# An attention kernel: maxima sent in two transfers, their transpose one step earlier, and the value matmuls of a step in two blocks, one per head

**Profile.** The page is one execution under the profiler, slowest core; times in us unless marked ns, Lnnn a source line. Parts: engine busy times, 40 slices in busy tenths (PEclk is TensorE's granted clock), DMA queues, the critical chain, the costliest instruction groups (busy, mean ns, idle before and its releaser), DMA issues.

```text
span 1098.6 us, 17146 instructions
## 1 busy us (share of the span) xinstructions
PE 930.2 (85%) x5035; PEld 395.1 (36%) x5036; DVE 764.1 (70%) x996; ACT 629.9 (57%) x1251; POOL 155.1 (14%) x530
## 2 busy tenths in 40 slices
PE   7999888878888788888888888888888888888998
PEld 5666533333332233333233332333233332322465
DVE  4777776676776777777767777776777767773365
ACT  3655316566665666666666656665566655667542
POOL 5333210000000000000000000000000101112130
PEclk8999868898888998888889888988898878899999
DMA  3243200000000000000000000000000000000011
GB/s 85 68 131 90 96 20 19 17 23 20 23 22 17 23 23 22 19 20 21 20 18 21 22 20 19 21 21 20 20 21 20 20 20 21 2 2 2 10 29 38
DMA packets 32082, 31.60 MB, mean 29 GB/s; under 512 B 11824, under 2 KB 24880, under 8 KB 32048
## 3 DMA queue, kind: packets, MB, share of 16 engines
q1 hardware_dynamic: 31360, 30.59, 9.3%
q10 hardware_dynamic: 688, 0.59, 0.2%
HBM read 21.73 MB, written 8.39 MB: 27 GB/s over the span
## 4 chain that ended last, share of the span: by engine, by line
PE 62%; SPq 12%; issue 8%; ACT 7%; DMA 5%; DVE 5%; DVEq 0%; POOL 0%; ACTq 0%
PE bank L973 21%; PE bank L961 20%; SPq L329 12%; ACT probs L596 6%; DMA q_op<-m_rows 5%; PE wide L926 4%; PE wide L861 4%; PE bank L872 4%; PE wide L862 4%; DVE o_s L763 2%; DVE m_neg L742 2%; PE bank L897 1%; PE bank L886 1%; PE bank L887 1%; DVE m_rows L755 1%
## 5 line engine op out<-in xcount | busy, mean ns | idle before, releaser
L742 DVE TENSOR_REDUCE m_neg<-wide 128x1 f32<-128x1024 f32 x512 | 607.0, 1213 | 239.3 <-PE wide L926 232.9
L596 ACT ACTIVATE probs<-bank 128x512 f32<-128x512 f32 x1024 | 533.6, 601 | 357.8 <-PE bank L961 357.5
L961 PE MATMUL bank<-q_op,k_op 64*128 64x512 f32 x1024 | 414.1, 496 | 114.6 <-DMA q_op<-m_rows 95.4
L926 PE MATMUL wide<-k_op,q_op 60*128 60x512 f32 x1024 | 438.5, 515 | 5.7 <-DVE m_neg L742 5.6
L961 PEld LDWEIGHTS bank<-q_op,k_op 64*128 64x128 f32 x1024 | 191.3, 209 | 462.7 <-ACT probs L596 271.2
L973 PE MATMUL bank<-probs,v 128*32 128x512 f32 x2048 | 311.6, 684 | 33.1 <-DVE o_s L763 30.1
L926 PEld LDWEIGHTS wide<-k_op,q_op 60*128 60x128 f32 x1024 | 191.5, 212 | 38.6 <-DVE m_neg L742 23.2
L973 PEld LDWEIGHTS bank<-probs,v 128*32 128x32 f32 x2048 | 43.0, 113 | 112.2 <-ACT probs L596 90.8
L659 DVE SCALAR_TENSOR_TENSOR gated<-th,wide 128x512 f32<-128x512 f32 x48 | 32.6, 679 | 50.6 <-ACT th L544 50.3
L444 POOL COPY v<-v_all 128x72 f32 (+1 forms) x32 | 8.1, 253 | 371.6 <-PE bank L973 371.6
L544 ACT ACTIVATE th<-wide 128x512 f32<-128x512 f32 x48 | 28.6, 595 | 47.0 <-PE wide L862 46.9
(11 more groups left out here) (87 smaller groups left out, 410.2 us busy)
## 6 DMA issues: line engine op xcount, KB each, us to landing
q_op<-q_spill SPq DMA_DIRECT2D x64, 128.0 KB
k_op<-k_spill SPq DMA_DIRECT2D x128, 64.0 KB
q_spill<-q_p SPq DMA_DIRECT2D x8, 512.0 KB, 3.7
q_op<-m_rows SPq DMA_DIRECT2D x256, 4.0 KB
x_n<-x SPq DMA_DIRECT2D x8, 256.0 KB, 3.0
x_r<-x SPq DMA_DIRECT2D x8, 256.0 KB, 3.4
k_spill<-k_p SPq DMA_DIRECT2D x8, 256.0 KB, 4.1
out<-out_c SPq DMA_DIRECT2D x8, 256.0 KB, 2.3
```

Of the source, the lines that this page charges most:

```text
L596: act.activation(probs[:, i % 2, g, 4 * half:4 * half + 4, :].rearrange("p t s -> p (t s)"), t_b[(4 * i + q) % 3][:, :], ACT.Exp, scale=SM ...
L742: dve.tensor_reduce(m_neg[:, par, g, st:st + 1], wide[g][:, :], AX.X, ALU.max, negate=True).then_inc(a_used, 1)
L926: i = mm(wide[g][:, 512 * half:512 * half + 512], q_op[rows, slot, P * st:P * st + P], k_op[rows, slot, 512 * half:512 * half + 512], star ...
L961: mm(t_b[idx % 3][:, :], k_op[rows, u, P * i:P * i + P], q_op[rows, u, 512 * half:512 * half + 512], start=True, stop=True).then_inc(t_rea ...
```

**Starting point.**

| what | before |
|---|---|
| time, median of 3 (lowest to highest) | 1099.62 us (1099.53 to 1100.23) |
| profiled execution, its time | 1100.62 us |
| profiled execution, its span | 1098.6 us |
| PE, DVE, ACT busy, share of the span | 85%, 70%, 57% |
| maxima, DVE reduce of 128x1024: busy, count, mean | 607.0 us, 512, 1213 ns |
| exponentials, ACT of 128x512: busy, count, mean | 533.6 us, 1024, 601 ns |
| transpose of value sums, DVE 128x512: count, median | 32, 706 ns |
| transpose of maxima, DVE 128x64: count, median | 32, 235 ns |
| PE waits for the transfers of the maxima | 95.4 us, 30 times |

**Task.**

```python
x = x + 0.5 * _L0_ffn_ref(_layernorm(x), w_gate, w_up, w_down)
x = x + _L0_attn_ref(_layernorm(x), Wq, Wk, Wv, memory, memory_norm, memory_weight)
x = x + 0.5 * _L0_ffn_ref(_layernorm(x), w_gate, w_up, w_down)
# in _L0_attn_ref, S = 1024, scale = 8 ** -0.5
scores = einsum('bsnd,btnd->bnst', q4, k4) * scale
a_dot = einsum('bnst,btnd->bsnd', softmax(scores), v4)
a_mem = (elu(q) @ memory) / (elu(q) @ memory_norm)
out = a_dot * (1.0 - sigmoid(memory_weight)) + a_mem * sigmoid(memory_weight)
```

**Change tried.** The maxima's rows are transposed so that all 128 rows of a tile lie side by side (four transposes of 32 partitions in place of one of 128), and go in two transfers rather than eight. LEAD is 4 rather than 3, and the transpose stands in step 5. `turn_sums` stands ahead of the first reduction of its step. The scores of a product no longer lag one product behind; the order of the heads is the same in every step. The value matmuls of a step come in two blocks of 256 columns, one for each head, each behind two pairs of products. Sixteen matmuls ahead of the attention loop (`keep_busy`) are dropped.

```diff
-LEAD = 3
+LEAD = 4
-MLOADS = GROUP * BLOCKS
+MLOADS = GROUP
-        m_rows = sb("m_rows", [P, GROUP, SQ])
+        m_rows = sb("m_rows", [SQ, GROUP, P])
-        def quarter(q, alone):
-            return (q % 2, q // 2) if alone else ((1, 0), (0, 0), (0, 1), (1, 1))[q]
+        def quarter(q):
+            return GROUP - 1 - q // 2, q % 2
...
-                    rows = q_op[HALF * g + MAXROW:HALF * g + MAXROW + MPARTS, slot, :].bitcast(f32).rearrange(
-                        "a (t b i) -> a t b i", b=BLOCKS, i=SQ)
-                    for b in range(BLOCKS):
-                        sp.dma_start(rows[:, :, b, :], m_rows[SQ * b:SQ * b + SQ, g, :]).then_inc(m_in, 16)
+                    rows = q_op[HALF * g + MAXROW:HALF * g + MAXROW + MPARTS, slot, :].bitcast(f32)
+                    sp.dma_start(rows.rearrange("a (t s) -> a t s", t=TILES), m_rows[:, g, :]).then_inc(m_in, 16)
...
-                dve.transpose(m_rows[:, :, :].rearrange("p g i -> p (g i)"),
-                              m_parts[:, :, :, :].rearrange("p g a t -> p (g a t)")).then_inc(m_turned, 1)
+                for b in range(BLOCKS):
+                    i = dve.transpose(m_rows[:, :, SQ * b:SQ * b + SQ],
+                                      m_parts[SQ * b:SQ * b + SQ, :, :, :].rearrange("p g a t -> p g (a t)"))
+                i.then_inc(m_turned, 1)
...
+                        if i == 1 and not (first and u == 0):
+                            turn_sums(J - 1, (u - 1) % 2)
                         if maxima:
                             row_maxima(J + n, (u + n) % 2, st, [0])
-                        if i == 1 and not (first and u == 0):
-                            turn_sums(J - 1, (u - 1) % 2)
                         if i == 2 and not (first and u == 0):
                             reciprocals(J - 1, (u - 1) % 2)
-                        if i == 6 and not (last and u == SLOTS - 1):
+                        if i == 5 and not (last and u == SLOTS - 1):
                             turn_max(J + 1)
...
-            def weigh_values(J, par, i):
+            def weigh_values(J, par, i, part):
-                pe.wait_ge(p_ready, at(32, J, 4 * i + 4))
-                if i == 0:
+                g = GROUP - 1 - part
+                pe.wait_ge(p_ready, at(32, J, 4 * i + 2 * part + 2))
+                if part == 0 and i == 0:
...
                 for b in range(BLOCKS):
-                    m = mm(pv_b[VPAD * b:VPAD * b + VPAD, :], v9[:, par, i, :], probs[:, i % 2, :, :, SQ * b:SQ * b + SQ],
-                           start=(i == 0), stop=(i == TILES - 1))
+                    m = mm(pv_b[VPAD * b:VPAD * b + VPAD, CH // 2 * g:CH // 2 * g + CH // 2], v9[:, par, i, :],
+                           probs[:, i % 2, g, :, SQ * b:SQ * b + SQ], start=(i == 0 and part == 0), stop=(i == TILES - 1 and part == GROUP - 1))
...
-            keep_busy(16)
...
-                            if q > 0:
-                                scores(J, u, i, q - 1, without_maxima(last, u, i))
-                            elif i > 0:
-                                scores(J, u, i - 1, 2 * GROUP - 1, without_maxima(last, u, i - 1))
-                            elif not (first and u == 0):
-                                scores(J - 1, (u - 1) % SLOTS, TILES - 1, 2 * GROUP - 1,
-                                       without_maxima(last, u - 1, TILES - 1))
+                            scores(J, u, i, q)
                             if not without_maxima(last, u, i):
                                 max_scores(it, u, J, n, st, q)
-                        if i > 0:
-                            weigh_values(J, u % 2, i - 1)
-                        elif not (first and u == 0):
-                            weigh_values(J - 1, (u - 1) % 2, TILES - 1)
+                            if q % 2 == 1:
+                                if i > 0:
+                                    weigh_values(J, u % 2, i - 1, q // 2)
+                                elif not (first and u == 0):
+                                    weigh_values(J - 1, (u - 1) % 2, TILES - 1, q // 2)
```

More of the change, by code:

```diff
@@ L128, in build @@
         o_n = sb("o_n", [P, GROUP, TILES, DH])
-        warm = sb("warm", [P, 512], bf16)
         wide = [ctx.enter_context(nc.psum_tensor(f"wide{n}", [P, 1024], f32)) for n in range(2)]
@@ L371, in _ @@
             pool.memset(neg_one[:, :], -1.0)
-            pool.memset(warm[:, :], 1.0)
             pool.memset(mem_s[:, :], 0.0)
@@ L594, in pairs @@
                             act.wait_ge(t_ready, at(32, J, 4 * i + q + 1))
-                            g, half = quarter(q, without_maxima(last, u, i))
+                            g, half = quarter(q)
                             act.activation(probs[:, i % 2, g, 4 * half:4 * half + 4, :].rearrange("p t s -> p (t s)"),
@@ L909, in _ @@
             stay_warm(14, pv_b)
-            def keep_busy(n):
-                for _ in range(n):
-                    mm(pv_b[:, :], ident_b[:, :], warm[:, :], start=True, stop=True)
             def max_scores(it, u, J, n, st, q):
@@ L949, in phase1, with scores @@
                 do(proj, pair, h, -1)
-            def scores(J, u, i, q, alone):
+            def scores(J, u, i, q):
                 idx = 4 * i + q
@@ L958, in scores @@
                     pe.wait_ge(p_ready, at(32, J, (-1, 0, -2)[idx] if idx < 3 else idx - 2))
-                g, half = quarter(q, alone)
+                g, half = quarter(q)
                 rows = slice(HALF * g, HALF * g + HALF)
@@ L972, in weigh_values @@
                 for b in range(BLOCKS):
-                    m = mm(pv_b[VPAD * b:VPAD * b + VPAD, :], v9[:, par, i, :], probs[:, i % 2, :, :, SQ * b:SQ * b + SQ],
-                           start=(i == 0), stop=(i == TILES - 1))
-                if i == TILES - 1:
+                    m = mm(pv_b[VPAD * b:VPAD * b + VPAD, CH // 2 * g:CH // 2 * g + CH // 2], v9[:, par, i, :],
+                           probs[:, i % 2, g, :, SQ * b:SQ * b + SQ], start=(i == 0 and part == 0), stop=(i == TILES - 1 and part == GROUP - 1))
+                if part == GROUP - 1 and i == TILES - 1:
                     m.then_inc(pv_done, 1)
@@ L1019, in _ @@
             attention_loop(pe, pairs)
-            scores(PAIRS - 1, SLOTS - 1, TILES - 1, 2 * GROUP - 1, True)
-            weigh_values(PAIRS - 1, 1, TILES - 1)
+            for part in range(GROUP):
+                weigh_values(PAIRS - 1, 1, TILES - 1, part)
             def phase3(pair, h):
```

**Outcome.** New time over old: 0.8394, so faster.

| what | before | after |
|---|---|---|
| time, median of 4 runs (lowest to highest) | 1099.57 us (1094.69 to 1100.23) | 925.1 us (916.06 to 930.24) |
| ratio, with 95% interval | 1 | 0.8394 (0.8311 to 0.8477) |
| granted TensorE clock, mean of the span | 0.885 | 0.975 |
| profiled execution, its time and span | as above | 916.06 us, 914.2 us |

What follows compares the result with a forecast made beforehand. TensorE's steps were taken to bound the loop, VectorE a floor close below: eight steps of 2.6 us plus 0.8 us make 21.6 us a pair, saving 167 us over 31 pairs; likeliest 935 us, range 905 to 975.

Steps and rivals of the forecast that it cites:

- The wait and the low clock behind it go: Start of each attention pair: TensorE's 3.17 us wait for the maxima and the 0.69 clock of two steps would vanish.
- The transfers would land some 2 us early: Maxima's rows, transposed about two steps earlier and sent in two transfers, would land some 2 us before the next pair's scores.
- The step stays at 2.55 to 2.7 us: Attention step on TensorE: two half-width value blocks at 0.5 to 0.6 us each, drain twice, one exponential wait gone.
- The transpose of the value sums now costs 0.8 us a pair: In the attention loop, this 0.71 us transpose would delay the next value block by about 0.8 us a pair.
- Three more small transposes cost half a microsecond of VectorE: VectorE's 19.68 us a pair would grow by about half a microsecond, a floor close below the pair time.
- A pair of 27.02 us before and 21.6 us after: Attention loop, pair of heads: 8 x 2.6 + 0.8 = 21.6 us, 5.4 us less than before, 167 us over 31 pairs.
- The matmuls dropped ahead of the loop give a few microseconds: Ahead of the attention loop: dropping these matmuls would save a few us, less possible losses in last steps without maxima.
- The way to slower, a value block of 256 columns as dear as one of 512: Value blocks at 1.00 us each: step 3.6 us, pair 29.6 us, kernel 1180 us; chance of slower 0.02.

**Why the prediction was right in its sum, and where its steps were off.**

The main cause of the measured outcome: TensorE no longer waits for the rows of the maxima at the start of each pair, and so keeps its full clock. The trace before had 95.4 us of such waits (30 of about 3.2 us), the trace after has none, and the mean granted clock rose from 0.885 to 0.975. The maxima's part of the change alone (two transfers, LEAD 4, the transpose in step 5, no matmuls ahead of the loop) brought the kernel to 963.07 us; the value part alone (two blocks of 256 columns, scores no longer one product late, the transpose of the sums ahead of its step's first reduction), with the wait left in, to 1059.46 us. So the first is worth 136 us and the second 40 us of the 174 us measured.

- **The wait and the low clock behind it go (right, but not all of the lost time was theirs).** Filling the wait with useless matmuls, and leaving it as long as it was, brought 1050.06 us: so the low clock alone had cost 49 us, and the other 87 us of the maxima's part are the wait itself and what little else that part changes. Behind an idle time of 3.17 us the granted clock was 0.50 in the first step, that is 1.2 GHz; behind one of 0.55 us (with the earlier transpose alone) and of 0.79 us (the kernel after with the lead taken back: LEAD 3 and the transpose in step 6 again) the clock stayed at 1.00. The prediction put all of the 6.2 us that the first two steps of a pair lost before down to the wait and the clock; 3.17 us were the wait and 1.95 us what filling it gave back, and the value block waited another 1.01 us for the transpose of the sums. Two pieces of the trace before, the window of that first step and this value block:

```profile
513.63:517.07 3.44, 3.44 (x15) 1.03 (x16) 2.36 (x2) 1.58 (x3) 0.00 (x0) 0.50 0.23 56
```

```profile
520.35 1.07 PE L973 MATMUL bank<-probs,v 128*32 128x512 f32 x8 [1.01 <-DVE o_s L763]
```

- **The transfers would land some 2 us early (about right, from a wrong count).** An estimate gives 1.7 us: with the lead taken back a product waited 0.79 us, and the lead brings the transpose one step of 2.46 us forward. The prediction counted about two steps; the transpose moves by one, and moving it alone cut the wait by 2.62 us, one step of 2.61 us. Nor did the prediction part the two ways in which the change wins time. Two transfers alone took 961.91 us, the earlier transpose alone 962.19 us: either was enough with steps of 2.61 us. With the shorter steps of the value part the lead was needed too: the kernel after with the lead taken back took 945.97 us, with 0.75 us of wait a pair.
- **The step stays at 2.55 to 2.7 us (the term mis-sized).** It measured 2.46 us. A value block of 256 columns took 0.57 us, as forecast, but the last products ahead of it took 0.33 us and not 0.43 us: I had read that figure from a product that stood alone behind a wait for an exponential, and behind the second of two products that follow each other the block starts sooner. A lone one still takes 0.42 us in the kernel after. The wait for an exponential between the third and fourth products is gone, as forecast: they start 0.33 us apart, before 0.61 us. By the Trainium skill, TensorEngine Tiling (Array Packing), Key Properties, a change of tiling mode drains TensorE. The trace is in line with it: the value block started 0.06 to 0.07 us before the modelled end of the products ahead of it, before and after, where a product behind another of its own shape started 0.16 us before that end.
- **The transpose of the value sums now costs 0.8 us a pair (right in size, but not new).** It measured 25.0 us over 30 waits, 0.83 us each. Before, it had taken 30.1 us over 28 waits.
- **Three more small transposes cost half a microsecond of VectorE (mis-sized, and its effect left out).** They cost 0.73 us (0.96 against 0.23 us), and they do reach TensorE: the step behind them took 2.84 us in place of 2.46 us. With the maxima's part of the change alone, a product behind them waited 0.49 us.
- **A pair of 27.02 us before and 21.6 us after (both slightly off, and both made the forecast gain too small).** The pair that I took as typical was shorter than the mean of 27.39 us, and after it was 21.17 us. That 21.6 us came so close is partly luck: eight steps were counted 1.1 us too long, and 0.7 us of delays were left out or too small (0.38 us behind the small transposes, 0.20 us in the first step, 0.11 us at the transpose of the sums). The gain was 0.8 us a pair larger than forecast, some 25 us over 31 pairs. With the one stop that the profiled run had (told below), which cost 6.2 us, an estimate is 935 - 25 + 6 = 916 us, and that run took 916.06 us. The median of the four, 925.1 us, lies between that and the forecast; what made the other runs slower is not shown.
- **The matmuls dropped ahead of the loop give a few microseconds (not seen).** With two transfers, these matmuls dropped and the earlier transpose the kernel took 963.07 us; with two transfers alone 961.91 us. Dropping them was not tried by itself.
- **The way to slower, a value block of 256 columns as dear as one of 512 (did not happen).** It took 0.57 us against 1.00 us.

**What to carry to other kernels.**

A periodic wait can cost more than its length when TensorE stands idle in it, as here the 3.17 us with half the clock behind them: look at the granted clock in the steps behind it, and price the two apart by filling the wait with harmless matmuls. Where a result arrives late, ask how much time is missing between producer and consumer before choosing a remedy: here fewer transfers or an earlier start each brought about 962 us, and the second became needed beside the first only when the steps got shorter. After such a repair read the next engine's sum (here VectorE, 20.44 of 21.16 us), as small additions to it now show: three small transposes more, 0.73 us of VectorE, made one step 0.38 us longer.

**What the runs showed that was not expected.**

One pair of the kernel after took 27.39 us in place of 21.17 us. Its first product, the window of that pair in two pieces and whole, and the instruction queue's DMA in its first six microseconds:

```profile
329.86 0.79 PE L954 MATMUL bank<-q_op,k_op 64*128 64x512 f32 x1 [4.33 <-issue]
```

```profile
325.17:331.00 5.83, 1.50 (x12) 0.63 (x4) 1.09 (x1) 1.00 (x3) 0.00 (x0) 0.89 0.24 63
331.00:336.00 5.00, 5.00 (x34) 1.60 (x32) 3.48 (x4) 2.72 (x6) 0.25 (x1) 0.50 0.11 42
...
325.17:352.56 27.39, 23.07 (x200) 8.35 (x192) 20.57 (x23) 17.36 (x33) 2.58 (x11) 0.88 0.08 23
```

```profile
q8 instruction: 3, 0.05, 4.7%
```

TensorE stood 4.33 us for nothing that the profile shows, then worked at a clock of 0.50, that is 1.2 GHz, for some 5 us. The pair is the first of a pass of the loop, which takes four pairs. The kernel after without the lead had three such stops (13.0 us in all), each at the first pair of a pass, and the kernels without the value part had none. The kernel after, with the lead or without, jumps back five times in its loop. In the two traces together, at each of the four stops three instruction packets moved in the first six microseconds of the pair, and at the six jumps without a stop none did. Over the span the instruction queue carried 18 packets before, 33 after, 51 in the kernel with three stops and 69 in the kernel with the value part alone, whose loop body on TensorE is as long; there no stop shows by itself, as TensorE waits for the maxima at the same place. The Trainium skill, Runtime: NRT & Kernel Launch, Instruction fetch mechanics, says that a taken branch whose target isn't in the window of instructions held makes the engine wait for a DMA fetch. The traces agree in that the stops stand where the loop jumps back, and at those jumps alone at which instruction packets move. That the packets were TensorE's, and that the longer loop body is the cause, was argued and not tried. The four runs after lie 1.5% apart, those of the maxima's part alone 0.3%; the slower the run after, the lower its mean granted clock (0.975, 0.972, 0.965 and 0.963). The profiled run, with one stop, was the fastest of the four; whether the others had more stays open, as they have no trace.
